# Mixture of experts on one core: 16 routed tiles of 256 tokens and 7 of 128 in place of 23 of 256

## The chip, the core and the metric

One core of a Trainium2 chip runs the whole program. The time is the device time in microseconds (us) of one execution; the number compared is the median of several executions. Lower is better.

## The reference

x has 8 x 256 tokens of width 256. First comes cross-attention: LayerNorm, 8 heads of 64 against 120 context rows for each batch, an output projection with bias, scaled by tanh(g_xattn) and added to x. Then a mixture of experts over the N = 2048 tokens:

```
h      = layernorm(x)
scores = softmax(h @ gate_w)                    # 8 experts
w, e   = top_2(scores); w = w / sum(w)
y      = sum over the token's two experts of w * (silu(h @ w_gate[e]) * (h @ w_up[e])) @ w_down[e]
y     += (silu(h @ ws_gate) * (h @ ws_up)) @ ws_down     # shared expert, every token
out    = x + tanh(g_ffn) * y
```

w_gate and w_up are 256 x 512 per expert, w_down 512 x 256, all in fp32.

## The kernel before

**Precision.** Every fp32 operand is split into a high part (fp32r) and the low remainder, and every product is three matmuls: high x high, high x low, low x high (PASSES, line 23; `product`, line 1181). A split is therefore a pair of operations, a cast on ScalarE (high) and a subtraction on VectorE or GpSimd (low), for weights as well as for tokens and hidden values. In the trace the subtractions of VectorE carry line 806, those of GpSimd line 577.

**Tiles.** After attention the feed-forward part runs over 31 tiles. Tiles 0 to 7 (SHARED) put 256 tokens each through the shared expert. Tiles 8 to 30 (ROUTED = 23) put 256 gathered rows each through one expert. A token has two rows, so there are 4096, and each expert's rows are padded to a multiple of 256; 23 tiles are enough for any routing. The rows lie in a DRAM buffer `xg`, filled by 32 indirect DMAs of GpSimd (line 572) once VectorE has worked out each row's slot (`pieces`, lines 1031 to 1087: softmax and first choice; second choice; `bases_and_slots`; `owners`, which writes the table `etab` of the expert of each tile). A row carries its token's number and its weight in two extra columns.

**One tile on TensorE** (`tile`, line 1377): the token rows of the next tile are transposed (`rows_in`, 4 transposes); half 1 of the gate and up products of this tile (`gate_up`, 24 matmuls); half 0 of the down product (`down`, 12 matmuls); half 0 of gate and up of the next tile (24); half 1 of down (12). So 72 matmuls of 256 columns and 4 transposes. In `gate_up` the weights are the stationary operand and 256 tokens stream through; in `down` 128 hidden columns of tokens are stationary and 256 columns of w_down stream.

**The other engines, per routed tile.** ScalarE (line 757): the cast of the transposed rows, two silus, two casts of the hidden values, and the casts of the four weight groups (gate/up half 0 and 1, 128 x 1024 each, down half 0 and 1, 128 x 512 each). VectorE (line 1112): the subtraction for the rows, the weight groups 3 and 0, two products silu x up (`hidden`), two subtractions of the hidden values (`hidden_low`), and the scaling of the result by the row's weight (`weigh`, two halves, line 1109). GpSimd (line 586): the subtractions of the weight groups 1 and 2 of the next tile, a wait until the previous tile's rows have been added, a copy of the two extra columns (`copy_meta`, line 584), then two indirect DMAs that add the result's rows into `out` (line 600). SyncE (line 428) loads the rows of the tile after next.

**Order.** Each engine works in its program order; semaphores join them (tx_* for rows, w_hi and w_lo for the weight groups, gu_done, silu_ready, h_* for hidden values, d_done and y_ready for the result, s_added for the additions in DRAM). Most are count-up semaphores, as in

```
pe.wait_ge(w_lo[h], cuts(t, routed))
pe.wait_ge(tx_lo, t + 1)
pe.wait_ge(h_lo, t * 2 + h - 1)
```

Gate and up weights, down weights and hidden values have one buffer per half, rows and results two. The index of a routed tile's expert is loaded into a register of each engine from `etab` (`expert`, line 262). On GpSimd, ScalarE, VectorE and TensorE the routed tiles run in a hardware loop of two tiles.

## Time and profile before

| | |
|---|---|
| median of 3 runs | 472.86 us (472.0 to 473.83) |
| the profiled execution's own time | 475.04 us |
| its span, first to last instruction | 473.3 us |
| PE matmul busy | 429.4 us (91%) |
| PE weight loads busy | 420.9 us (89%) |
| VectorE, ScalarE, GpSimd busy | 304.1, 269.4, 285.3 us |
| mean granted TensorE clock | 0.977 |

The span lies 1.74 us below the profiled execution's own time, and that execution lies 2.2 us above the median of the runs. PE is the matmul row, PEld the weight loads that overlap it, DVE VectorE, ACT ScalarE, POOL GpSimd, SPq the DMA-issuing queue of SyncE. An engine's name with a q (ACTq) marks what its sequencer does, which is not counted as busy.

### The profile page before, as it was taken

The numbers are of one execution on the slowest core, as the hardware profiler recorded it, in microseconds if no ns is written. First come the engines' busy times: TensorE is split into PE (matmuls) and PEld (weight loads), VectorE is DVE, ScalarE is ACT, GpSimd is POOL, SyncE is SP. The second block draws the span as 40 slices with busy tenths as digits, with TensorE's granted clock in tenths as the row PEclk, the third lists the DMA queues.
The fourth block names the chain that finished last, engine by engine and source line by source line (L and its number), as shares of the span: only waits on it lengthen the run. The fifth ranks groups of instructions, "written<-read, shape, count | busy, mean of one in ns | idle before, by whom it ended". The sixth has DMA issues, their size and how long they took to land.

```text
span 473.3 us, 10440 instructions
## 1 busy us (share of the span) xinstructions
PE 429.4 (91%) x3544; PEld 420.9 (89%) x3544; DVE 304.1 (64%) x529; ACT 269.4 (57%) x612; POOL 285.3 (60%) x250
## 2 busy tenths in 40 slices
PE   0769989999999888899989999999999999999980
PEld 0659989989989888899989999999999999999980
DVE  5566587787776665775435765765765765765750
ACT  1346856847748765523325666676676666666540
POOL 7204406515324262067763488888888888888872
PEclk9967999999999999999999999999999999999996
DMA  5999910010000002879873233333343333333232
GB/s 165 250 359 286 244 49 23 2 38 22 0 24 1 24 24 71 286 243 287 295 270 112 68 56 56 61 62 56 61 61 56 64 58 56 65 57 57 45 38 30
DMA packets 41846, 48.28 MB, mean 102 GB/s; under 512 B 3324, under 2 KB 35516, under 8 KB 41820
## 3 DMA queue, kind: packets, MB, share of 16 engines
q1 hardware_dynamic: 33548, 37.55, 27.6%
q0 software_dynamic: 8272, 10.39, 13.8%
q8 instruction: 15, 0.25, 0.2%
q14 instruction: 11, 0.09, 0.1%
HBM read 27.14 MB, written 20.79 MB: 101 GB/s over the span
## 4 chain that ended last, share of the span: by engine, by line
PE 65%; DMA 12%; issue 7%; DVE 6%; ACT 4%; POOL 2%; SPq 2%; POOLq 1%; DVEq 0%; ACTq 0%
PE psum L1185 45%; PE psum L1372 14%; DMA out_dram<-ys 6%; DMA xr<-in_L_xattn_Wv_dram 4%; ACT prob L655 3%; PE psum L1291 2%; DVE pT L806 2%; PE psum L1238 1%; POOL out_dram L600 1%; PE psum L1276 1%; PE psum L1167 1%; DVE stats L891 1%; DMA out_dram<-ys,meta 1%; DMA xin<-xg 1%; PE psum L1267 1%
## 5 line engine op out<-in xcount | busy, mean ns | idle before, releaser
L1185 PE MATMUL psum<-tx,wgu 128*128 128x256 f32 x1488 | 187.4, 282 | 2.7 <-issue 1.9
L1185 PEld LDWEIGHTS psum<-tx,wgu 128*128 128x128 f32 x1488 | 178.6, 188 | 3.4 <-issue 2.5
L600 POOL DMA_INDIRECT out_dram<-ys,meta x46 | 89.0, 1934 | 29.9 <-DVE ys L1109 19.3
L1372 PE MATMUL psum<-wdn,hs 128*128 128x256 f32 x744 | 96.6, 279 | 2.3 <-DVE hs L806 1.5
L1372 PEld LDWEIGHTS psum<-wdn,hs 128*128 128x128 f32 x744 | 90.9, 188 | 2.5 <-issue 2.5
L694 ACT ACTIVATE hid<-psum 128x512 f32<-128x512 f32 x62 | 37.1, 599 | 92.4 <-PE psum L1185 92.4
L922 DVE TENSOR_TENSOR psum<-hid,psum 128x512 f32<-128x512 f32 x62 | 43.0, 694 | 67.9 <-ACT hid L694 67.6
L577 POOL TENSOR_TENSOR wgu<-raw,wgu 128x1024 fp32r<-128x1024 f32 x23 | 67.5, 2934 | 7.6 <-ACT wgu L686 7.6
L475 POOL TENSOR_TENSOR prob<-prob,rden 128x960 f32<-128x960 f32 x16 | 28.7, 1792 | 60.9 <-DVE rden L861 60.6
L806 DVE TENSOR_TENSOR hs<-psum,hs 128x512 fp32r<-128x512 f32 x62 | 42.5, 686 | 21.6 <-ACT hs L698 21.6
L686 ACT CAST wgu<-raw 128x1024 fp32r (+1 forms) x48 | 50.0, 1047 | 0.0
L655 ACT ACTIVATE prob<-psum,mx 128x120 f32<-128x120 f32 x128 | 44.5, 399 | 2.6 <-DVE mx L856 2.6
L698 ACT CAST hs<-psum 128x512 fp32r<-128x512 f32 x62 | 36.5, 588 | 13.3 <-DVE psum L922 12.0
L577 POOL TENSOR_TENSOR wdn<-raw,wdn 128x512 fp32r<-128x512 f32 x23 | 41.0, 1781 | 0.0
L572 POOL DMA_INDIRECT xg<-xr,pos x32 | 31.0, 969 | 11.4 <-issue 11.4
L1185 PE MATMUL psum<-xT,wq_s 128*128 128x256 f32 x192 | 29.1, 309 | 3.5 <-issue 3.5
L655 ACT ACTIVATION_READ_ACCUMULATOR prob<-psum,mx 128x1 f32 x128 | 31.3, 245 | 0.0
L1185 PEld LDWEIGHTS psum<-xT,wq_s 128*128 128x128 f32 x192 | 27.1, 214 | 4.0 <-issue 3.7
L686 ACT CAST wdn<-raw 128x512 fp32r (+1 forms) x48 | 30.3, 637 | 0.0
L806 DVE TENSOR_TENSOR wgu<-raw,wgu 128x1024 fp32r<-128x1024 f32 x24 | 29.2, 1215 | 0.0
L690 ACT CAST tx<-psum 128x512 fp32r<-128x512 f32 x31 | 18.3, 592 | 14.2 <-issue 7.1
L668 ACT CAST pT<-psum 120x1024 fp32r<-120x1024 f32 x16 | 15.9, 1035 | 16.6 <-PE psum L1238 16.6
(148 smaller groups left out, 623.6 us busy)
## 6 DMA issues: line engine op xcount, KB each, us to landing
xg<-pad SPq DMA_DIRECT2D x23, 258.0 KB, 7.5
xin<-xg SPq DMA_DIRECT2D x23, 258.0 KB, 2.8
...
```

Source lines behind the costliest of these rows:

```text
L475: nc.gpsimd.tensor_tensor(prob[:, j], prob[:, j], rden[:, j].unsqueeze(2).to_broadcast([P, HEADS, M]), ALU.mult).then_inc(norm_ready, 1)
L572: pool.indirect_dma_start(out=xg, out_offset=bass.IndirectOffsetOnAxis(ap=pos[:, k, j:j + 1], axis=0), in_=xr[k][:, j, :], in_offset=None) ...
L577: nc.gpsimd.tensor_tensor(group_split(g, LO), group_raw(e, g), f32(group_split(g, HI)), ALU.subtract).then_inc(w_lo[g], 1)
L600: pool.indirect_dma_start(out=out, out_offset=bass.IndirectOffsetOnAxis(ap=meta[:, p, j, 0:1].bitcast(U32), axis=0), in_=ys[:, p, j], in_o ...
L655: i = nc.scalar.activation(prob[:, j, h], sc[:, h // 4, h % 4], ACT.Exp, bias=mx[:, j, h:h + 1], accum_out=den[:, j, h:h + 1])
L686: nc.scalar.copy(group_split(g, HI), group_raw(e, g)).then_inc(w_hi[g], 1)
L694: nc.scalar.activation(hid[:, h], GATE[h], ACT.Silu).then_inc(silu_ready, 1)
L698: nc.scalar.copy(flat(hs[h][:, HI]), UP[h]).then_inc(h_hi, 1)
L806: nc.vector.tensor_tensor(dst, src, hi, ALU.subtract).then_inc(done, 1)
L922: nc.vector.tensor_tensor(UP[h], hid[:, h], UP[h], ALU.mult).then_inc(h_ready, 1)
L1185: i = nc.tensor.matmul(dst, lhs(a, k), rhs(c, k), start=(n == 0 and u == 0), stop=(n == len(ks) - 1 and u == 2))
L1372: i = nc.tensor.matmul(YB[j], hs[h][:, a, m, j * P:(j + 1) * P], wdn[h][:, c, m], start=(h == 0 and m == 0 and u == 0), stop=(h == 1 and m ...
```

## The change

Each expert's rows now fill 128-row blocks: as many 256-row tiles as fit, and at most one 128-row tile for the rest. The 23 routed tiles are 16 wide and 7 narrow ones. The narrow ones stand at places 2, 5, 8, 11, 14, 17 and 22 of the routed order, that is, they are tiles 10, 13, 16, 19, 22, 25 and 30.

- In a narrow tile the 128 tokens are stationary in `gate_up` and 256 weight columns stream: 12 matmuls per half instead of 24. The hidden values come out with tokens on the partitions, so `turn_hidden` transposes them (2 transposes per half) before `down`, which has 6 matmuls per half.
- TensorE's order: `rows_in` runs two tiles ahead (after the first half of `down`); in a narrow tile both halves of `down` come after `gate_up` of the next tile.
- GpSimd subtracts one weight group only, group 0 of the tile after next, into a second buffer (`wgu_other`) on even routed tiles; groups 1, 2 and 3 are VectorE's. The extra columns come by a DMA of their own from `xg`, eight buffers deep, in place of `copy_meta`.
- `expert` is called ahead of every weight group, not once per tile, and takes a fixed place of `etab`.
- `bases_and_slots` and `owners` have more steps, for the two sorts of tile.
- All loops over tiles are unrolled. `xg` has 39 blocks of 128 rows in place of 46.

```diff
+BLOCKS = N * TOP // P + E - 1
+NARROW = E - 1
+WIDE = (BLOCKS - NARROW) // 2
+ROUTED = WIDE + NARROW
 TILES = SHARED + ROUTED
+NARROW_AT = [*range(2, 3 * NARROW - 3, 3), ROUTED - 1]
 SLOT_STEPS = 2 + 2 * 4
...
+def group_split(g, part, t=0):
+    if g == 0 and t >= SHARED and (t - SHARED) % 2 == 0:
+        return wgu_other[:, part]
     return (wgu[g] if g < 2 else wdn[g - 2])[:, part]
+def gate_up_weights(t, h):
+    return wgu_other if h == 0 and t >= SHARED and (t - SHARED) % 2 == 0 else wgu[h]
...
+def slot_rows(t):
+    rows_of = xg[first_row(t):first_row(t) + blocks(t) * P].rearrange("(j q) c -> q j c", q=P)
+    sp.dma_start(xin[:, t % 2, 0:blocks(t)], rows_of[:, :, 0:H]).then_inc(x_loaded[t % 2], 16)
+    sp.dma_start(meta[:, t % METAS, 0:blocks(t)], rows_of[:, :, IDC:RW]).then_inc(x_loaded[t % 2], 16)
...
+for t in range(SHARED, TILES):
+    if exists(t + 2):
+        split_low(t + 2, 0)
+    if t > SHARED:
+        pool.wait_ge(s_added, added(t - 1))
+    pool.wait_ge(x_loaded[t % 2], routed_loads(t))
+    pool.wait_ge(y_ready, t + 1)
+    for j in range(blocks(t)):
+        pool.indirect_dma_start(
+            out=out,
...
+def split_high(t, g):
+    e = expert(act, t) if routed(t) else E
+    nc.scalar.copy(group_split(g, HI, t), group_raw(e, g)).then_inc(w_hi[g], 1)
...
 def silu(t, h):
     act.wait_ge(gu_done, t * 2 + h + 1)
+    n = blocks(t) * R
+    nc.scalar.activation(hid[:, h, 0:n], GATE[h][:, 0:n], ACT.Silu).then_inc(silu_ready, 1)
 def hidden_high(t, h):
+    if h == 0 and narrow(t - 1):
+        act.wait_ge(d_done, t * 2 - 1)
+    if narrow(t):
+        act.wait_ge(ht_done, 2 * sum(narrow(u) for u in range(t)) + h + 1)
+        nc.scalar.copy(hs[h][:, HI, :, 0:P], HTB[h].rearrange("p (m n) -> p m n", n=P)).then_inc(h_hi, 1)
...
+def split_next(t, g):
+    if routed(t + 1):
+        if g > 1:
+            act.wait_ge(d_done, t * 2 + g - 1)
+        split_high(t + 1, g)
+def tile(t):
+    if t == 0:
         act.wait_ge(shifted, 1)
         nc.scalar.activation(score[:], shift[:], ACT.Exp).then_inc(expd, 1)
+        rows_high(2)
+        act.wait_ge(d_done, 1)
+        hidden_high(1, 0)
+        return
+    silu(t, 1)
+    if t == SHARED - 1:
+        rows_high(SHARED)
+    if narrow(t):
+        hidden_high(t, 0)
+    split_next(t, 1)
+    if narrow(t):
+        if exists(t + 2):
+            split_high(t + 2, 0)
+        hidden_high(t, 1)
+        if exists(t + 1):
+            silu(t + 1, 0)
+        split_next(t, 2)
+        if exists(t + 2):
+            rows_high(t + 2)
     else:
         hidden_high(t, 1)
+        if t == 1:
+            act.wait_ge(prefix_done, 1)
+            nc.scalar.copy(flat(inside[:]), BE[:, 0:T * E])
+            nc.scalar.copy(flat(total[:]), BE[:, T * E:2 * T * E]).then_inc(counts_ready, 1)
+        split_next(t, 2)
+        if exists(t + 2) and t not in (SHARED - 2, SHARED - 1):
+            rows_high(t + 2)
+        if routed(t + 2) and not narrow(t + 1) and t >= SHARED - 1:
+            split_high(t + 2, 0)
+        if exists(t + 1):
             silu(t + 1, 0)
+        if t == SHARED - 1:
+            rows_high(SHARED + 1)
+        if routed(t + 2) and narrow(t + 1):
+            split_high(t + 2, 0)
+    if exists(t + 1) and not narrow(t + 1):
         hidden_high(t + 1, 0)
...
+    then(V.tensor_tensor(square[:], tokens_e[:].unsqueeze(1).unsqueeze(3).to_broadcast([P, 2, E, E]),
+                         count_r[:].unsqueeze(2).to_broadcast([P, 2, E, E]), ALU.is_gt))
     then(V.tensor_reduce(tiles_e[:], square[:], AX.X, ALU.add))
+    then(V.tensor_tensor(tiles_e[:, 1], tiles_e[:, 1], tiles_e[:, 0], ALU.subtract))
+    then(V.tensor_tensor(square2[:], more[:].unsqueeze(1).to_broadcast([P, 2, E, E]),
+                         tiles_e[:].unsqueeze(2).to_broadcast([P, 2, E, E]), ALU.mult))
     then(V.tensor_reduce(base_e[:], square2[:], AX.X, ALU.add))
+    wide_before, wide_own = base_e[:, 0], tiles_e[:, 0]
+    then(V.tensor_tensor(over[:, 0:1], base_e[:, 0, 0:1], tiles_e[:, 0, 0:1], ALU.add))
+    V.tensor_scalar(limit[:], wide_own, float(R), None, ALU.mult)
+    then(V.tensor_scalar(base_w[:], wide_before, float(R), None, ALU.mult))
+    then(V.tensor_scalar(over[:, 1:2], over[:, 0:1], 2.0, -2.0 * WIDE, ALU.mult, ALU.add))
+    then(V.tensor_scalar(over[:, 1:2], over[:, 1:2], 0.0, None, ALU.max))
+    then(V.tensor_scalar(place[:], base_e[:, 1], over[:, 1:2], None, ALU.add))
+    V.tensor_scalar(spill[:], place[:], float(NARROW) - 0.5, None, ALU.is_gt)
+    V.tensor_scalar(over[:, 0:1], over[:, 0:1], float(R), None, ALU.mult)
+    then(V.tensor_scalar(full[:], place[:], float(P), float(WIDE * R), ALU.mult, ALU.add))
+    then(V.tensor_scalar(square2[:, 0, 0], full[:], over[:, 0:1], -1.0, ALU.subtract, ALU.mult))
+    then(V.tensor_tensor(square2[:, 0, 0], square2[:, 0, 0], spill[:], ALU.mult))
+    then(V.tensor_tensor(full[:], full[:], square2[:, 0, 0], ALU.add))
+    then(V.tensor_tensor(full[:], full[:], limit[:], ALU.subtract))
+    then(V.tensor_tensor(full[:], full[:], base_w[:], ALU.subtract))
     dve.wait_ge(slot_step, SLOT_STEPS)
+    then(V.tensor_tensor(beyond[:], slot[:], limit[:].unsqueeze(1).to_broadcast([P, T, E]), ALU.is_ge))
+    V.tensor_tensor(slot[:], slot[:], base_w[:].unsqueeze(1).to_broadcast([P, T, E]), ALU.add)
+    then(V.tensor_tensor(beyond[:], beyond[:], full[:].unsqueeze(1).to_broadcast([P, T, E]), ALU.mult))
+    then(V.tensor_tensor(slot[:], slot[:], beyond[:], ALU.add))
     for k in range(TOP):
         i = V.tensor_tensor(picked[k][:], sel[k][:], slot[:], ALU.mult)
     then(i)
 def owners():
...
+def split_next(t, g):
+    if routed(t + 1):
+        split_low(t + 1, g)
+def tile(t, between=None):
+    if t == SHARED - 1:
         dve.wait_ge(etab_ready, 1)
         for e in range(E):
             dve.wait_ge(s_raw[e], 48)
+    if t > 0:
+        hidden(t, 1)
+    if t == SHARED - 1:
+        rows_low(SHARED)
+    if narrow(t):
+        hidden_low(t, 0)
+    split_next(t, 1)
+    if t > 0:
+        hidden_low(t, 1)
+    if exists(t + 2) and not narrow(t) and t not in (SHARED - 2, SHARED - 1):
+        rows_low(t + 2)
+    if between:
+        between()
+    if not narrow(t):
+        split_next(t, 2)
+    if exists(t + 1) and t > 0:
+        hidden(t + 1, 0)
+    if exists(t + 2) and narrow(t):
+        rows_low(t + 2)
+    if t == SHARED - 1:
+        rows_low(SHARED + 1)
+    if routed(t):
+        weigh(t)
+    else:
+        weigh_shared(t)
+    if narrow(t):
+        split_next(t, 2)
+    if exists(t + 1) and not narrow(t + 1):
+        hidden_low(t + 1, 0)
+    split_next(t, 3)
+for t in range(TILES):
+    tile(t, pieces[2 * t] if 2 * t < len(pieces) else None)
+    if 2 * t + 1 < len(pieces):
+        pieces[2 * t + 1]()
...
+def turn_hidden(t, h):
+    pe.wait_ge(h_ready, t * 2 + h + 1)
+    if h == 0:
+        pe.wait_ge(counts_ready, 1)
+    else:
+        pe.wait_ge(y_ready, t)
+    for m in range(KD // 2):
+        i = nc.tensor.transpose(HTB[h][:, m * P:(m + 1) * P], hid[:, h, m * P:(m + 1) * P], ident[:])
+    i.then_inc(ht_done, 1)
...
+def tile(t):
+    if t > 0:
+        gate_up(t, 1)
+    if t == SHARED - 1:
+        rows_in(SHARED)
+    if narrow(t):
+        turn_hidden(t, 0)
+    else:
+        down(t, 0)
+        if t == 1:
+            count_prefixes()
+        if exists(t + 2) and t not in (SHARED - 2, SHARED - 1):
+            rows_in(t + 2)
+    if exists(t + 1) and t > 0:
+        gate_up(t + 1, 0)
+    if t == SHARED - 1:
+        rows_in(SHARED + 1)
+    if narrow(t):
+        turn_hidden(t, 1)
+        down(t, 0)
+        if exists(t + 2):
+            rows_in(t + 2)
+    down(t, 1)
+for t in range(TILES):
+    tile(t)
```


## Rows read from the trace of the kernel before

**Rows 1.** Busy by window: length, PE, PEld, DVE, ACT, POOL, clock, DMA, GB/s

```profile
300.00:340.00 40.00, 40.00 (x346) 40.00 (x345) 25.52 (x40) 25.89 (x42) 35.33 (x23) 1.00 0.39 59
```

**Rows 2.** Timeline of tile 13: weight loads, one silu (start, length, engine, line)

```profile
304.19 0.46 PEld L1291 LDWEIGHTS psum<-ident,xin 128*128 128x128 f32 x4
...
304.61 2.87 PEld L1185 LDWEIGHTS psum<-tx,wgu 128*128 128x128 f32 x24
...
307.42 1.47 PEld L1372 LDWEIGHTS psum<-wdn,hs 128*128 128x128 f32 x12
...
307.73 0.60 ACT L694 ACTIVATE hid<-psum 128x512 f32<-128x512 f32 x1 [1.33 <-PE psum L1185]
...
308.81 2.88 PEld L1185 LDWEIGHTS psum<-tx,wgu 128*128 128x128 f32 x24
...
313.04 0.45 PEld L1291 LDWEIGHTS psum<-ident,xin 128*128 128x128 f32 x4
```

**Rows 3.** Timeline, GpSimd in tile 13, one VectorE split, and the first routed split

```profile
255.99 2.43 POOL L577 TENSOR_TENSOR wgu<-raw,wgu 128x1024 fp32r<-128x1024 f32 x1 [2.13 <-ACT wgu L686]
...
306.08 1.22 DVE L806 TENSOR_TENSOR wgu<-raw,wgu 128x1024 fp32r<-128x1024 f32 x1
...
306.37 2.37 POOL L600 DMA_INDIRECT out_dram<-ys,meta  x1 [0.91 <-DVE ys L1109]
...
310.06 2.97 POOL L577 TENSOR_TENSOR wgu<-raw,wgu 128x1024 fp32r<-128x1024 f32 x1
```

**Rows 4.** Groups by line and shape: ScalarE and VectorE in the tiles (busy, mean ns | idle)

```profile
L686 ACT CAST wgu<-raw 128x1024 fp32r x46 | 47.9, 1040 | 0.0
...
L694 ACT ACTIVATE hid<-psum 128x512 f32<-128x512 f32 x62 | 37.1, 599 | 92.4 <-PE psum L1185 92.4
...
L806 DVE TENSOR_TENSOR hs<-psum,hs 128x512 fp32r<-128x512 f32 x62 | 42.5, 686 | 21.6 <-ACT hs L698 21.6
...
L690 ACT CAST tx<-psum 128x512 fp32r<-128x512 f32 x31 | 18.3, 592 | 14.2 <-issue 7.1 <-DMA raw<-in_L_ffn_w_down_dram 4.1 <-PE psum L1291 3.0
```

**Rows 5.** Timeline, a ScalarE copy of 128 columns

```profile
199.64 0.27 ACT L774 COPY inside<-psum 128x128 f32<-128x128 f32 x1 [1.27 <-PE psum L1359]
```

**Rows 6.** Line 264, ScalarE's queue: address work, register loads (ns min/median/max)

```profile
L264 ACTq FUSED_REGOPS  x66: 46/152/168, 244.4 to 446.7; - x66
...
L264 ACTq TENSOR_LOAD <-etab x46: 273/281/488, 243.8 to 446.4; - x46
```

**Rows 7.** Timeline, routing on VectorE to the first routed rows

```profile
192.38 0.29 DVE L1035 TENSOR_REDUCE small<-score 128x16 f32<-128x128 f32 x1 [0.29 <-ACT score L767]
...
194.23 0.46 PEld L1291 LDWEIGHTS psum<-ident,xr 128*128 128x128 f32 x4
...
201.83 0.40 DVE L1058 TENSOR_REDUCE tokens_e<-total 128x8 f32<-128x128 f32 x1
...
203.47 0.19 DVE L1064 TENSOR_SCALAR tiles_e<-base_e 128x8 f32<-128x8 f32 x1
...
206.46 1.15 POOL L572 DMA_INDIRECT xg<-xr,pos  x1 [1.97 <-issue]
...
245.97 0.96 POOL L572 DMA_INDIRECT xg<-xr,pos  x1 [0.30 <-issue]
...
250.39 0.98 SPq L387 DMA_DIRECT2D xin<-xg  x2
...
253.55 0.42 PEld L1291 LDWEIGHTS psum<-ident,xin 128*128 128x128 f32 x4 [0.48 <-DMA xin<-xg]
```

**Rows 8.** Timeline, the end of the program

```profile
458.98 1.56 POOL L600 DMA_INDIRECT out_dram<-ys,meta  x1 [0.31 <-issue]
...
462.43 0.88 DVE L1109 TENSOR_SCALAR ys<-psum,meta 128x256 f32<-128x256 f32 x2 [1.80 <-DMA out_dram<-ys,meta]
...
464.11 1.55 POOL L600 DMA_INDIRECT out_dram<-ys,meta  x1 [3.58 <-DVE ys L1109]
...
465.97 1.55 POOL L600 DMA_INDIRECT out_dram<-ys,meta  x1 [0.31 <-issue]
```

399 lines of the change are left out of this document (158 added, 241 removed).

## The prediction, written before the changed kernel was run

> **What bounds the kernel now.** I read the busy time by window first. In the routed part TensorE and its weight loads are busy for all 40.00 us of a 40 us stretch, at a granted clock of 1.00 (the 2.4 GHz level), while VectorE has 25.5, ScalarE 25.9 and GpSimd 35.3 us [rows 1]. Then the timeline of one tile: the reader should see that each weight-load block starts where the last one stopped. 24 matmuls take 307.42 - 304.61 = 2.81 us and 12 take 308.81 - 307.42 = 1.39 us, 117 ns each; the 4 transposes take 0.42 us, 105 ns each; the tile takes 313.04 - 304.19 = 8.85 us, which is 72 x 0.117 + 0.42 [rows 2]. So TensorE sets the pace by itself, with no gap, and GpSimd runs close behind it. Two stretches are not of this kind. Before the routed part a chain VectorE, 32 indirect DMAs, load of the first rows decides when tile 8 can be transposed [rows 7]. After the last product VectorE, GpSimd and a DMA end the program [rows 8].
>
> **The tiles on TensorE.** A narrow tile has 36 matmuls of the same shape and 6 transposes: 36 x 0.117 + 6 x 0.105 = 4.84 us, 4.01 less than now. I take 117 ns for the narrow `gate_up` as well: operands change places, but 128 x 128 stationary and 256 moving columns stay, and `down`, in which tokens are already stationary, runs at the same pace. I write D(t) for the end of tile t on TensorE, and count from `rows_in(8)` at 253.55 to D(29), which by 8.85 us per tile after 313.04 is 454.7: 201.1 us. The narrow tiles 10, 13, 16, 19, 22 and 25 take 6 x 4.01 = 24.1 off, and half 0 of tile 30's `gate_up`, with 12 matmuls fewer, 1.4. Together -25.5 us, if nobody is late.
>
> **What is late next.** I follow the queues through a wide tile t whose successor is narrow, from D(t-1) = 0. ScalarE sees a product about 0.3 us after the weight loads end (307.42 to 307.73) [rows 2]. Its queue is: silu (0.60) from 3.1, cast of group 1 (1.04 [rows 4]), cast of the hidden values, of group 2 and of the rows (0.59, about 0.63, 0.59), silu of the narrow tile, then cast of group 0 of tile t+2 (1.04); the figure for group 2 is half of a weight cast and a fixed part. A 256-column operation lies between 0.27 us for 128 columns and 0.60 for 512 [rows 4, 5], 0.38 by a straight line. The sum is 3.1 + 0.60 + 1.04 + 0.59 + 0.63 + 0.59 + 0.38 + 1.04 = 8.0 us. GpSimd's subtraction takes 2.43 us where nothing is before it (2.97 where the record begins under an indirect DMA) [rows 3]: 10.4, with hand-offs 10.6. TensorE wants that group after gate_up 2.81, down 1.40, transposes 0.42, narrow gate_up 1.40, down 1.40, narrow gate_up 1.40 and two transposes 0.21: 9.0. It idles 1.6 us. Part of this shows earlier, at down(t,1): the cast of the hidden values is behind that of group 1 and ends at 5.3, their subtraction on VectorE behind that of group 1 (4.8 to 6.0), so it ends near 6.7; TensorE is there at 6.0. The idle times don't add, since TensorE waits for group 0 anyway. After the narrow tile, VectorE has to scale its result and subtract rows, group 2 and hidden values (0.69 for each 512 columns [rows 4]) before down(t+2,0), about 3.2 us of work after D(t+1) against 2.81 us of gate_up: 0.4 to 0.5 idle. That is 2.1 per narrow tile.
>
> GpSimd can be blocked besides. An indirect DMA that starts 0.29 us after a VectorE subtraction of two SBUF operands (306.08, 1.22 us) takes 2.37 us, one with VectorE out of the way 1.55 [rows 3, 8]: it waits until that subtraction is over. VectorE gets such subtractions for groups 1, 2 and 3 now, in place of 0 and 3, and group 3 (about 0.7 us) can fall on GpSimd's. I add half of it: 2.5 us per narrow tile, 15 us for six. The ends are 0 and 3.8 us (2.1, all of 0.7, and 1.0 for register loads, below).
>
> The Trainium skill (SBUF — State Buffer, Who interferes with whom) calls the port pair of VectorE and GpSimd an exclusive lock, the loser waiting for the whole instruction. The trace agrees, with its 0.82 us. By that rule either engine may be the loser; if VectorE is, it has room here and the sum would be 13 us in place of 15.
>
> The same skill (VectorE: DVE Perf Modes, The TRN2 errata) speaks against halving operands: every ScalarE and VectorE instruction has a fixed cost. For 256 columns on ScalarE from PSUM its formula gives (172 + 256) / 1.2 = 357 ns, an estimate from that page; this leaves the sum as it is.
>
> **GpSimd's own pace** becomes easy: 2.43 for one subtraction, 0.80 from y_ready to the first indirect DMA [rows 8], 2.37 + 0.31 + 1.55 for two [rows 3, 8]: 7.5 us in a wide tile, 4.8 in a narrow one, against 22.5 us for two wide and one narrow on TensorE. The copy of the extra columns goes; the DMA in its place is asked for two tiles ahead, so I cost it at nothing. Were it slow, it would hold `rows_in`, as both count on one semaphore. In a wide tile before a wide one I find every hand-over at least 0.7 us early, and cost nothing. A register load is 0.28 us plus 0.15 for the address [rows 6], 0.43, with hand-overs 0.47; ScalarE has two at the head of a tile now and gets four, one ahead of each weight group. Of the two now, 0.9 us, only 0.34 is seen as waiting (7.1 us in 21 waits) [rows 4]: the rest runs behind the operation before it. Each new one follows an operation of 0.6 us or a wait for TensorE, and I take 0.
>
> **The routing chain gets longer, and nothing hides it.** First, `rows_low(2)` now precedes softmax on VectorE. rows_in(2) is moved ahead of 12 matmuls, so it starts at 194.23 - 1.40 = 192.8; transposes and hand-over 0.7, cast 0.59, subtraction 0.69: VectorE begins its reduction at 195.0, not 192.38 [rows 7]: +2.6. The first half of down of tile 1 then waits 2 us as well. Second, before `bases_and_slots` now stand the cast of tile 1's hidden values and `rows_low(3)`: I work out 205.3 for its start, not 201.83, +3.5 in all. Third, 13 more steps that wait for each other and 6 that don't. A small step lasts 0.19 us [rows 7], about 0.2 with its hand-over, a step of 128 columns 0.3, and two unwaited ones count as one: +3.5. The first scatter moves from 206.46 to 213.5. The 31 that follow come every 1.27 us (206.46 to 245.97 in 31 steps), so nothing is made up. The first xin load goes from 250.39 to about 257.5, and with the second DMA per tile and the stores ahead of it on SyncE's queue `rows_in(8)` from 253.55 to 261.2: +7.6 us. TensorE doesn't get there earlier than 258.6, since the longer `bases_and_slots` holds hidden(2,0) and so down(2,0). Ends: +4 (only the steps), +10 (SyncE's queue of stores slips too). The ScalarE stall that held TensorE for 1.6 us near 245 goes, and gains nothing, since the rows come later.
>
> **The end.** Now: D(29) = 454.7 to 473.3, 18.6 us. After: result 29 is scaled at +1.2, its second indirect DMA starts 0.80 + 1.55 + 0.6 later and is seen done 3.46 us after that (458.98 to 462.43) [rows 8]; the narrow tile's own result is ready earlier, and waits for it: +7.6. Then 0.80 + 1.55 and the closing 5.8 (467.5 to 473.3): 15.8. That is -2.8.
>
> **Sum.** 473.3 + 7.6 - 25.5 + 15 - 2.8 = 467.6, or -5.7 us. The profiled execution's own time of 475.04 would be 469.3; its median of runs, 2.2 lower, gives 472.86 - 5.7 = 467.2. I say 467.
>
> **Rivals.**
> *No idle per narrow tile.* If ScalarE and GpSimd keep up, only the chain is paid: 467 - 15 + 2 = 454. For it: GpSimd loses a subtraction per tile, and on the average no engine has more than TensorE. Against it: the order on ScalarE, which puts group 0 behind the narrow silu. 0.2.
> *All is given back at the narrow tiles.* If group 3 on VectorE delays GpSimd each time and the next wide tile is late by a further 0.5 us, idle is 3.7 us: 467 + 6 x 1.2 = 474, no change. 0.17.
> *Register loads on the path; slower.* Place: ScalarE ahead of groups 1, 2 and 0. If each load is issued only when the operation before it is over, three of 0.47 us come on top of 2.5 in each narrow tile (6 x 1.4 = 8.4), and each of 16 wide tiles, which has 0.7 us to spare, loses 0.2 (0.47 on ScalarE, 0.47 on VectorE): 3.2. 467 + 11.6 = 479. It decides from idle times of (25.5 + 2.8 - 7.6) / 6 = 3.4 us per narrow tile. Against it: more than half of the loads' time is hidden now. 0.13.
> Unrolling I cost at nothing: the shared tiles and the last three are unrolled already, and the instructions per tile are of the same number. That the change does less than it says I can rule out: the counts of matmuls follow from its loops.
>
> **Numbers.** Forecast 467, 0.5, its own range 462 to 472. The range that holds 8 in 10 leaves out the slower rival and the better half of the first: 454 to 475. Measurements of this kernel tell 0.5% (2.4 us) from no change. Faster than 470.5: 0.44 of the forecast's 0.5, all of the first rival: 0.64. Within: 0.05 and most of the second: 0.2. Slower: 0.16.
>
> **What would show it.** Right: narrow tiles with 36 matmuls at 117 ns; TensorE waiting 1 to 2 us ahead of half 0 of the wide tile after each narrow one, released by GpSimd; first scatter at 213, `rows_in(8)` near 261; D(29) near 452. Wrong: matmuls of the narrow kind above 117 ns, TensorE idle in wide tiles, a granted clock below 1.00 in the routed part, or a first scatter before 209.

## The result, and the profile after

The changed kernel takes 470.61 us (median of 16 runs, 468.46 to 471.77), the kernel before 473.31 us in as many runs beside it: a ratio of 0.9946 (95% interval 0.9927 to 0.9966), or -2.6 us (-3.5 to -1.6). The forecast was -5.7.

The profiled execution of the changed kernel has a span of 470.0 us, 3.3 less than before. Read it by the prediction's steps. First the busy time in the same 40 us of the routed part, with the columns of [rows 1]:

```profile
300.00:340.00 40.00, 37.38 (x306) 36.30 (x305) 29.62 (x47) 26.59 (x43) 25.97 (x13) 1.00 0.31 49
```

GpSimd fell from 35.3 to 26.0 us and the weight loads, which had filled all 40.00, to 36.3: TensorE now waits for 3.7 us of 40, at an unchanged granted clock of 1.00. The timeline of the weight loads says where (start, length, line, what it loads; in brackets the idle time ahead of it and what ended it). It is one cycle, wide tile 12, narrow tile 13, wide tile 14:

```profile
302.06 2.95 PEld L1257 LDWEIGHTS psum<-tx,wgu 128*128 128x128 f32 x24
304.93 1.49 PEld L1458 LDWEIGHTS psum<-wdn,hs 128*128 128x128 f32 x12
306.37 0.46 PEld L1363 LDWEIGHTS psum<-ident,xin 128*128 128x128 f32 x4
306.80 1.49 PEld L1257 LDWEIGHTS psum<-wgu,tx 128*128 128x128 f32 x12
309.03 1.49 PEld L1458 LDWEIGHTS psum<-wdn,hs 128*128 128x128 f32 x12 [0.74 <-issue]
...
312.97 2.90 PEld L1257 LDWEIGHTS psum<-tx,wgu_other 128*128 128x128 f32 x24 [0.83 <-POOL wgu_other L606]
...
321.17 1.49 PEld L1458 LDWEIGHTS psum<-wdn,hs 128*128 128x128 f32 x12 [0.23 <-issue]
...
327.12 2.94 PEld L1257 LDWEIGHTS psum<-tx,wgu 128*128 128x128 f32 x24
```

Take three things from it. First, the gaps: 0.74 us ahead of the second half of tile 12's down product, 0.83 ahead of half 0 of tile 14's `gate_up`, released by GpSimd, 0.23 ahead of `down` of tile 14. Second, the pace. 24 matmuls take 304.93 - 302.06 = 2.87 us and 12 take 306.37 - 304.93 = 1.44, 119.5 ns each; before it was 2.81 and 1.39, 117 ns [rows 2]. Third, the narrow `gate_up` is not slower by itself: 12 of its matmuls take 1.45 us at 310.45, as the 12 of `down` do.

Now the stages, each from the start of a weight-load block in the timeline. The two blocks that bound the routed loop after the change:

```profile
260.97 0.42 PEld L1363 LDWEIGHTS psum<-ident,xin 128*128 128x128 f32 x4 [0.51 <-DMA meta<-xg]
...
453.90 1.50 PEld L1257 LDWEIGHTS psum<-wgu,tx 128*128 128x128 f32 x12
```

| | before | after | measured | predicted |
|---|---|---|---|---|
| start of `rows_in(8)` | 253.55 | 260.97 | +7.4 | +7.6 |
| from there to D(29) | 201.3 | 192.9 | -8.4 | -25.5 + 15 = -10.5 |
| D(29) to the span's end | 18.5 | 16.1 | -2.4 | -2.8 |
| span | 473.3 | 470.0 | -3.3 | -5.7 |

D(29) before is 454.83, the start of the block that follows it. VectorE's and GpSimd's steps on the way to the first routed rows, the answer to [rows 7]:

```profile
194.18 0.28 DVE L1076 TENSOR_REDUCE small<-score 128x16 f32<-128x128 f32 x1
...
203.96 0.39 DVE L1100 TENSOR_REDUCE tokens_e<-total 128x8 f32<-128x128 f32 x1
...
211.11 0.25 DVE L1140 CAST pos<-slot_f 128x16 uint32<-128x16 f32 x2
```

The first reduction is 1.8 us later than before (192.38), where 2.6 was worked out; the start of `bases_and_slots` is 2.1 later (201.83), where 3.5 was; then 7.15 us of small steps follow to the slots. The first scatter (one of the 32 indirect DMAs that fill `xg`) starts at 212.39, 8.4 us after that start where it was 4.6: the steps add 3.8, and 3.5 was worked out. That is 5.9 us later than before, and `rows_in(8)` is 7.4 later. The DMA that releases it is the added one (`meta<-xg`), but that SyncE's longer queue adds the remaining 1.5 us isn't shown: from the first scatter to `rows_in(8)` it is 48.6 us here and 47.1 before, and 47.3 and 47.5 in the runs early and once, which have the same order of work there.

Two things the forecast did not have. The first transposes of the router's rows (`psum<-ident,xr`) start at 160.61 after and at 161.48 before, though nothing ahead of them was to change: 0.9 us of the stage before `rows_in(8)` is such scatter, and without it the chain is 8.3 us longer, not 7.4. And while TensorE waits for the longer steps its granted clock falls: 0.83 in the stretch from 205 to 225 us, where the kernel before has 1.00 and is busy throughout (weight loads 15.5 of 20 us against 20.0). At `rows_in(8)` TensorE still waits 0.51 us for the DMA, so this does not set the end of the stage, but by no more than that.

So two of the three stages came near what was worked out. The routed loop, between 260.97 and 453.90, is where the forecast failed, and what the experiments take apart.

### The profile page after: what moved, and what is told of

Its sections match the earlier page's. It is cut to its first block, busy times and chain, and to the rows that moved or that the text cites. A ratio compares the mean times of both kernels' runs of the same rounds, so it can differ in the third digit from the quotient of the medians.

```text
span 470.0 us, 9550 instructions
## 1 busy us (share of the span) xinstructions
PE 414.5 (88%) x3306; PEld 401.2 (85%) x3306; DVE 315.6 (67%) x568; ACT 266.7 (57%) x611; POOL 233.5 (50%) x196
## 4 chain that ended last, share of the span: by engine, by line
PE 66%; DVE 12%; ACT 8%; DMA 4%; issue 4%; POOL 3%; ACTq 1%; POOLq 0%; SPq 0%; DVEq 0%
PE psum L1257 45%; PE psum L1458 13%; DMA out_dram<-ys 3%; ACT prob L662 3%; PE psum L1363 2%; DVE pT L839 2%; POOL wgu L606 2%; POOL wgu_other L606 2%; DVE xn L861 1%; PE psum L1310 1%; ACT wgu L694 1%; PE psum L1348 1%; PE psum L1239 1%; DMA meta<-xg 1%; DVE stats L924 1%
## 5 line engine op out<-in xcount | busy, mean ns | idle before, releaser
L1257 PE MATMUL psum<-tx,wgu 128*128 128x256 f32 x960 | 123.5, 285 | 2.6 <-POOL wgu L606 2.0
L1257 PEld LDWEIGHTS psum<-tx,wgu 128*128 128x128 f32 x960 | 118.5, 192 | 3.6 <-POOL wgu L606 2.7
L705 ACT ACTIVATE hid<-psum 128x512 f32<-128x512 f32 (+1 forms) x62 | 34.2, 552 | 61.1 <-PE psum L1257 60.5
L606 POOL TENSOR_TENSOR wgu_other<-raw,wgu_other 128x1024 fp32r<-128x1024 f32 x12 | 31.8, 2652 | 34.9 <-ACT wgu_other L694 34.9
L839 DVE TENSOR_TENSOR hs<-psum,hs 128x512 fp32r<-128x512 f32 (+1 forms) x62 | 38.6, 623 | 13.5 <-ACT hs L712 8.3
L606 POOL TENSOR_TENSOR wgu<-raw,wgu 128x1024 fp32r<-128x1024 f32 x11 | 29.1, 2642 | 23.4 <-ACT wgu L694 23.4
L839 DVE TENSOR_TENSOR wdn<-raw,wdn 128x512 fp32r<-128x512 f32 x46 | 35.4, 769 | 5.0 <-ACT wdn L694 3.7
L694 ACT CAST wdn<-raw 128x512 fp32r x46 | 28.6, 622 | 15.8 <-PE psum L1458 9.1
L694 ACT CAST wgu<-raw 128x1024 fp32r x34 | 35.4, 1050 | 3.4 <-issue 2.7
L1257 PE MATMUL psum<-tx,wgu_other 128*128 128x256 f32 x192 | 24.8, 285 | 1.7 <-POOL wgu_other L606 1.7
```

The costliest lines, as they stand in the source:

```text
L606: nc.gpsimd.tensor_tensor(group_split(g, LO, t), group_raw(e, g), f32(group_split(g, HI, t)), ALU.subtract).then_inc(w_lo[g], 1)
L694: nc.scalar.copy(group_split(g, HI, t), group_raw(e, g)).then_inc(w_hi[g], 1)
L705: nc.scalar.activation(hid[:, h, 0:n], GATE[h][:, 0:n], ACT.Silu).then_inc(silu_ready, 1)
L839: nc.vector.tensor_tensor(dst, src, hi, ALU.subtract).then_inc(done, 1)
L1257: i = nc.tensor.matmul(dst, lhs(a, k), rhs(c, k), start=(n == 0 and u == 0), stop=(n == len(ks) - 1 and u == 2))
```

## The experiments

Times are medians; each ratio is against the kernel before, run on the same chip in the same session, so compare ratios with one another, not microseconds. The changed kernel's is 0.9946. Of the profiles I quote the length of a cycle (wide, wide, narrow), which depends on nothing ahead of the loop. By the prediction's terms a cycle with no gap at 117 ns a matmul is 2 x 8.85 + 4.84 = 22.54 us. The changed kernel's is 327.12 - 302.06 = 25.06. Its 180 matmuls cost 180 x 2.3 ns = 0.41 us more than at 117 ns (2.3 ns is the loss over `gate_up` and `down` together: the starts of successive weight loads in the routed loop lie 116.6 ns apart before, 119.0 after, on the mean), and the rest, 2.1 us, is waiting: the three gaps printed are 1.80, and each hides another 0.1 (a block's length ends some 0.07 us behind the next one's start where nothing waits).

### Why are all matmuls slower? Where operands start in SBUF

The instruction stream of a wide tile is what it was, the clock is, and even the 24 matmuls of a shared tile that start at 253.23, ahead of all routed work, take 2.87 us. What did change for them is in no line of the diff that speaks of TensorE: `count_r` grew by 32 bytes, `meta` and `xin` changed size, and every buffer behind them moved. Modulo 512, the weights start at byte 480 before and at 0 after (`wgu_other` at 128), the rows `tx` at 0 in both, the hidden values at 32 before and 128 after. (These are the allocator's addresses.) I tried it from both ends.

**moved**: the kernel before, with unused tensors that bring its operands to where the change put them.

```diff
+        sb("space1", [P, 8])
...
+        sb("space2", [P, 120])
...
+        sb("space3", [P, 24])
```

They stand behind `ident`, ahead of `tx` and ahead of `hid`.

> The kernel before, all of its work unchanged, with three unused tensors (32, 480 and 96 bytes per partition) so that the gate/up and down weights, the rows and the hidden values start at the same byte within 512 bytes as in the changed kernel (weights 0 in place of 480, hidden values 128 in place of 32, rows 0 as before). Theory 'placement': the pace of 256-column matmuls in the tiles goes from 117.1 ns to the 119.5 ns of the changed kernel; some 2200 of them are in the tiles, so the time rises by about 5 us (1.1%). Theory 'unrolled code or this chip on that day': nothing changes, ratio within 0.3% of 1, 24 matmuls stay at 2.81 us.

477.06 us, a ratio of 1.0085 (1.0053 to 1.0118): slower by 4.0 us for nothing but unused bytes.

```profile
303.73 2.93 PEld L1188 LDWEIGHTS psum<-tx,wgu 128*128 128x128 f32 x24
306.59 1.49 PEld L1375 LDWEIGHTS psum<-wdn,hs 128*128 128x128 f32 x12
308.01 2.94 PEld L1188 LDWEIGHTS psum<-tx,wgu 128*128 128x128 f32 x24
310.88 1.25 PEld L1375 LDWEIGHTS psum<-wdn,hs 128*128 128x128 f32 x10
```

24 matmuls take 2.87 us (308.01 to 310.88), as in the changed kernel. From `rows_in(8)` to D(29) it takes 456.63 - 251.83 = 204.8 us, 3.5 more than before. The loop has 22 tiles of 72 matmuls and 48 more of tile 7 behind `rows_in(8)`, 1632 in all, and at 118.8 ns in place of 116.6 (mean distance of weight loads) they cost 3.6.

**placed**: the changed kernel with such tensors, so that weights start at 480 and hidden values at 32 again.

```diff
+        sb("space1", [P, 120])
...
+        sb("space2", [P, 8])
...
+        sb("space3", [P, 104])
...
+        sb("space4", [P, 112])
```

> The changed kernel, all of its work unchanged, with four unused tensors so that weights, rows and hidden values start at the same byte within 512 bytes as in the kernel before (weights 480, the second buffer of group 0 too, hidden values 32). Theory 'placement': 24 matmuls take 2.81 us again in place of 2.87; some 1980 matmuls after 190 us give 4.5 to 5 us, so the time falls from 470.6 to about 466. Theory 'unrolled code or chip': 2.87 us stays and the time too.

466.48 us, 0.9855 (0.982 to 0.989), 4.3 us under the changed kernel. The pace is back at 2.81 to 2.84 us for 24. From `rows_in(8)` to D(29) it is 448.76 - 257.52 = 191.2 us, 10.0 less than the kernel before, where 10.5 was predicted. Against the changed kernel the loop gains only 1.7 us. Its 1404 matmuls at 2.3 ns less would give 3.2:

```profile
305.18 1.44 PEld L1462 LDWEIGHTS psum<-wdn,hs 128*128 128x128 f32 x12 [0.75 <-issue]
309.11 2.87 PEld L1261 LDWEIGHTS psum<-tx,wgu_other 128*128 128x128 f32 x24 [0.88 <-POOL wgu_other L610]
317.27 1.45 PEld L1462 LDWEIGHTS psum<-wdn,hs 128*128 128x128 f32 x12 [0.30 <-issue]
330.01 1.44 PEld L1462 LDWEIGHTS psum<-wdn,hs 128*128 128x128 f32 x12 [0.75 <-issue]
```

The cycle is 330.01 - 305.18 = 24.83, 0.23 shorter and not 0.41: the two later gaps grew. The gaps of the whole loop add up to 12.6 us in the changed kernel and 13.8 here. A faster engine that still has to wait for the same chain waits longer. The rest is that the pace is not wholly back: weight loads lie 117.0 ns apart on the mean, 2.0 less than after and not 2.4, and those of the narrow `gate_up`, whose operands have changed places, 118.1.

The rest of the 4.3 us lies outside the loop, most of it ahead, where single executions with the same order of work differ by up to 2.4 us (`rows_in(8)` at 253.55 before, 251.17 in the run fixed_before). Most of that difference is there before the feed-forward part begins. The first transposes of the router's rows start at 161.48 and 158.89 in these two, and at 160.61 and 158.40 in the changed kernel and in placed. It goes with TensorE's granted clock over the first 160 us, which single executions get differently: 158.5 to 159.8 in three at 0.99, 158.4 to 159.5 in three at 0.98, 160.5 to 160.9 in five at 0.97, 161.5 in the one at 0.96. So a `rows_in(8)` of one execution can't be compared with another's to better than this.

**pace** asks whether matmuls by themselves depend on it: nothing of the reference is computed, only groups of matmuls run whose operands start at different bytes.

```diff
+for k in range(24): nc.tensor.matmul(begin(n, k), st[:, (k % 8) * 256 + s:(k % 8) * 256 + s + 128],
+                                     mv[:, (k % 6) * 256 + m:(k % 6) * 256 + m + 256], ...)
```

> The disputed cost by itself: nothing of the reference, 60 groups of 24 matmuls each (128 x 128 stationary, 256 columns moving, fp32r as in the experts), where only the start bytes of the two operands in SBUF differ, modulo 512, in six places of the moving operand and ten of the stationary one. My theory (the pace depends on where operands start): groups between 2.75 us (114 ns a matmul) and 2.87 us (119.5 ns) by the start bytes, repeatable within 0.01 us, and those with both at a multiple of 512 or 128 not among the fastest. The rival (the pace differs by contention with other engines' accesses in SBUF and the placement only shifts that): all groups alike within 0.01 us, near 2.75.

The 60 groups take 2.80 to 2.88 us, mean 2.84, and none the 2.75 that was expected of the fastest. So they are not alike, but neither (480,0) nor (0,0) was among the pairs: the two buffers themselves start at byte 128. Undecided, hence a second one.

**pace2**: groups of 96, at the kernels' own pairs.

> The matmul's pace by itself once more, nothing of the reference, in groups of 96 matmuls (128 x 128 stationary, 256 columns moving, fp32r) with the start bytes that the kernels have, modulo 512: stationary and moving at (0,0) as after the change, (480,0) as before it, (128,0), (32,0), (480,480), (0,480), (32,32), (480,32), each twice, first with the other engines idle, then with ScalarE copying and VectorE and GpSimd subtracting in SBUF. The run pace had groups of 24 from 2.80 to 2.88 us, the same ten values in the same order where the moving operand's start had moved by 256 bytes, and a mean of 2.84. My theory (start bytes alone): (480,0) takes 11.25 us, (0,0) 11.45, in both phases. Rival one (the start bytes matter by whom else they meet): alike in the quiet phase, apart by over 1% in the busy one. Rival two (it isn't the operands of the matmul but the placement of what the other engines read and write): alike in both phases.

```profile
27.11 11.59 PEld L85 LDWEIGHTS psum<-mv,st 128*128 128x128 f32 x96
38.63 11.28 PEld L86 LDWEIGHTS psum<-mv,st 128*128 128x128 f32 x96
49.84 11.46 PEld L87 LDWEIGHTS psum<-mv,st 128*128 128x128 f32 x96
```

L85 has its operands at (0,0), L86 at (480,0): 38.63 - 27.11 = 11.52 us against 49.84 - 38.63 = 11.21, 120.0 and 116.8 ns a matmul. Every pair repeats within 0.02 us. From 208.7 to 390 us the other engines work, as the windows show (columns of [rows 1]):

```profile
100.00:140.00 40.00, 40.00 (x347) 40.00 (x346) 0.00 (x0) 0.00 (x0) 0.00 (x0) 1.00 0.01 1
220.00:260.00 40.00, 40.00 (x340) 40.00 (x340) 39.59 (x13) 38.82 (x38) 39.06 (x13) 1.00 0.01 1
...
400.00:440.00 40.00, 40.00 (x341) 40.00 (x340) 39.10 (x27) 0.00 (x0) 10.06 (x4) 1.00 0.01 1
```

and there (0,0) takes 11.51 and 11.51 us and (480,0) 11.21 and 11.20. Both rivals fall: it is neither contention nor what other engines touch. The start bytes of the matmul's own two operands set its pace.

**pace3** maps it, 96 pairs in groups of 48.

> A map of the matmul's pace over start bytes, nothing of the reference: groups of 48 matmuls (128 x 128 stationary, 256 columns moving, fp32r), the moving operand starting at 0, 32 and 512 modulo 1024, the stationary one at each of 0, 32, ... 992. In the run pace2 what decided was, in seven of eight pairs, the distance of the two starts modulo 512: 0 gave 119.9 ns a matmul, 480 gave 116.8, 32 gave 118.2, 128 gave 118.6; and (480,32), at a distance of 448, 113.4. Theory one (the distance alone decides): the three rows of the map are the same curve, shifted by 32 and by 512, lowest at a distance of 448. Theory two (where each operand lies decides too): the rows differ by over 0.5% at equal distances, and 113.4 is reached only for some starts of the moving operand.

Start-to-start times divided by 48, by the distance (start of the stationary operand less start of the moving one) modulo 256 bytes:

| distance | 0 | 32 | 64 | 96 | 128 | 160 | 192 | 224 |
|---|---|---|---|---|---|---|---|---|
| ns per matmul | 119.9 | 118.3 | 117.8 | 117.4 | 118.5 | 119.7 | 117.8 | 117.8 |

All 96 groups lie within 0.3 ns of this row but the first of the second curve (117.1 at 224): theory one, with a period of 256 and not 512, and the lowest time not at 448 (192 here) as it said but at 96. The 60 groups of pace agree with the row within 1.4 ns (a group of 24 is read to 0.4). It gives the changed kernel's `gate_up` well: 0 for the weights `wgu` (119.9; measured 119.5) and 128 for `wgu_other`, which reads 118.5 ns by the map and takes 312.97 to 315.82 = 2.85 us for 24, 118.7 ns.

It gives the kernel before less well. `gate_up` had 480 - 0, that is 224: 117.8 by the map, 116.8 for this pair in pace2, 2.81 / 24 = 117.1 in the kernel. `down` had 32 - 480, that is 64: 117.8 by the map, 116.3 on the mean in the loop; after, it has 128: 118.5, and 118.6 on the mean. So the distance alone gives 2.1 of `gate_up`'s 2.4 ns and 0.7 of `down`'s 2.3. And (480,32) took 113.4 ns in pace2, where the map has 117.8. The two runs differ in how the operands walk through the buffers (eight and six steps of 1 KB in pace2, seven and six in pace3), but the walk alone isn't it: in pace, which also walks in eight and six, the eight pairs at that distance took 117.5 to 117.9. What makes 113 ns is left open, and a kernel with it wasn't tried.

### What do the gaps at the narrow tiles wait for?

**early** moves ScalarE's cast of group 0 to the front, ahead of group 1, and on VectorE the hidden values ahead of group 1, in the wide tile before a narrow one.

```diff
+                ahead = routed(t) and narrow(t + 1)
+                if ahead:
+                    if exists(t + 2):
+                        split_high(t + 2, 0)
+                    hidden_high(t, 1)
                 split_next(t, 1)
...
```

> The changed kernel with another order in the six wide tiles that stand before a narrow one: ScalarE casts group 0 of the tile after next directly behind its first silu, then the hidden values, then group 1; VectorE takes the hidden values ahead of group 1. Theory of the prediction: the cast ends at 4.75 us from the tile's start in place of 8.0, GpSimd has group 0 ready by about 8.7, before TensorE wants it at 9.1; of about 2.1 us idle per narrow tile (0.75 ahead of the wide tile's second half of down, 0.8 to 1.1 ahead of group 0, 0.25 behind the narrow tile) 1.5 go, 9 us in all, so 461.5. Rival: GpSimd is still busy with the indirect DMAs until 6.2 and group 1 now comes late, so that 0.5 to 1 us per narrow tile stays: 465 to 468.

471.37 us, 0.9962 (0.9936 to 0.9988), nothing gained; it reaches neither of the two expectations. The wait for GpSimd is gone and another stands in its place. The timeline of VectorE, GpSimd and the weight loads:

```profile
279.99 2.77 DVE L843 TENSOR_TENSOR wgu<-raw,wgu 128x1024 fp32r<-128x1024 f32 x1 [0.46 <-ACT wgu L694]
...
278.69 2.98 POOL L606 TENSOR_TENSOR wgu<-raw,wgu 128x1024 fp32r<-128x1024 f32 x1
...
282.81 1.36 PEld L1265 LDWEIGHTS psum<-wgu,tx 128*128 128x128 f32 x11 [1.68 <-DVE wgu L843]
```

VectorE's subtraction for group 1 begins inside GpSimd's for group 0 and takes 2.77 us in place of 1.23. It ends 1.09 us after GpSimd's does, close to its own full time. It stood still until GpSimd had finished, and TensorE waits 1.68 us for it. The gap ahead of the wide tile's second half of `down` (0.74) is gone too, as the prediction's account of it has it: there VectorE's subtraction of the hidden values stood behind that of group 1.

**mid** puts the cast of group 0 behind group 1 and the hidden values, not ahead of them, and VectorE's subtraction of group 2 behind `weigh`.

```diff
                     hidden_high(t, 1)
+                    if routed(t) and narrow(t + 1) and exists(t + 2):
+                        split_high(t + 2, 0)
...
-                if not narrow(t):
+                if not narrow(t) and not narrow(t + 1):
                     split_next(t, 2)
...
```

> The changed kernel with two moves in the wide tile that stands before a narrow one: ScalarE rounds half 0 of the tile after the next right behind the high part of that tile's hidden rows, ahead of half 2 and of the rows, and VectorE's subtraction for half 2 goes behind its weighing. My theory: the wait of 0.75 to 1.08 us ahead of half 0 of the wide tile after each narrow one is ScalarE's order; half 0 is then ready some 8.9 us after the cycle's start, before TensorE asks for it (9.05 to 9.8), and the idle time falls from 2.1 to 1.05 us in each of 6 cycles: -6 us against the changed kernel, a ratio of 0.983 against the kernel before. The rival, by the last run: the port that GpSimd and VectorE share is what limits; another of their subtractions is stretched from 1.2 to 2.8 us, the stall stands before another half, and the time stays at that of the changed kernel within 1.5 us (0.993 to 0.997).

467.61 us, 0.9857 (0.981 to 0.9905).

```profile
284.08 1.48 PEld L1458 LDWEIGHTS psum<-wdn,hs 128*128 128x128 f32 x12 [0.75 <-issue]
295.67 1.49 PEld L1458 LDWEIGHTS psum<-wdn,hs 128*128 128x128 f32 x12 [0.51 <-issue]
308.55 1.49 PEld L1458 LDWEIGHTS psum<-wdn,hs 128*128 128x128 f32 x12 [0.74 <-issue]
```

The gap ahead of group 0 is gone for good, a cycle is 308.55 - 284.08 = 24.47, 1.5 of it waiting. It gains 4.2 us and not 6: the gap behind the narrow tile grew from 0.23 to 0.51. That VectorE's group 2, which comes later here, makes it grow is argued and not tested, and mid moves two things at once. But the gap ahead of group 0 went in early as well, where group 2 stayed: the order on ScalarE was a cause, as my theory had it, and was worth less.

**fixed_expert** replaces each loaded expert index by a constant, so the tiles use the wrong experts' weights.

```diff
-            return eng.value_load(etab[0:1, n:n + 1], min_val=0, max_val=E - 1)
+            return (t - SHARED) % E
```

> The changed kernel, with each tile's expert a constant (the tile's number modulo 8) in place of the value loaded from the table into a register; so the wrong experts' weights are used, and what it computes is not the reference's. It leaves out every register load of an expert index on the three weight queues. My theory: these loads stand on queues with time to spare, 0 to -1 us. The rival of the prediction (register loads on the path, 2 or 3 times as many issues as before): -6 to -10 us, a ratio near 0.975.

464.63 us, 0.9791 (0.9741 to 0.9841): 7.3 us under the changed kernel. My theory of "0 to -1" falls. The profiled execution, the slowest of its four, gains 3.9 of span and 4.5 in the loop, and its cycles show where:

```profile
310.08 1.48 PEld L1457 LDWEIGHTS psum<-wdn,hs 128*128 128x128 f32 x12 [0.47 <-issue]
...
313.70 2.91 PEld L1256 LDWEIGHTS psum<-tx,wgu_other 128*128 128x128 f32 x24 [0.51 <-POOL wgu_other L605]
...
334.22 1.49 PEld L1457 LDWEIGHTS psum<-wdn,hs 128*128 128x128 f32 x12 [0.47 <-issue]
```

24.14 us a cycle, 0.92 less. The gap behind the narrow tile is gone, the two others are a third shorter. Two runs ask what this means: is it the loads (and not that constants spare a wait or an address), and was it there before?

**once** loads each tile's index once per engine, at the head of a tile (on ScalarE for the tile after the next, on VectorE for the next), and keeps it.

```diff
             def tile(t):
+                if t >= SHARED - 1 and routed(t + 2):
+                    loaded[t + 2] = expert(act, t + 2)
...
-                e = expert(act, t) if routed(t) else E
+                e = loaded[t] if routed(t) else E
...
```

> The changed kernel, with each tile's expert index loaded into a register once on ScalarE and once on VectorE (at the head of a tile, ScalarE's for the tile after the next, VectorE's for the next), and kept for the weight groups, in place of a load ahead of each group; what is computed is the same. With constants in place of the loads a cycle of two wide and one narrow tile took 24.1 in place of 25.1 us. My theory now: the loads ahead of the weight groups stand on ScalarE's path in the narrow tiles, so most of this comes back without touching the data: 4 to 6 us under the changed kernel, a ratio of 0.982 to 0.986 against the kernel before. The rival: the gain of the constants came from elsewhere (weights that are always ready, other addresses in the raw weights), or one load at the head costs as much as four hidden ones: within 1.5 us of the changed kernel, 0.992 to 0.997.

465.51 us, 0.983 (0.9779 to 0.9881). From `rows_in(8)` to D(29) it takes 447.52 - 260.10 = 187.4 us, 5.5 less than the changed kernel, and a cycle 24.25. The loads by kind and queue, first in the changed kernel, then in this one (duration min/median/max in ns):

```profile
L310 ACTq TENSOR_LOAD <-etab x92: 272/279/483, 258.2 to 454.2; - x92
```

```profile
L310 ACTq TENSOR_LOAD <-etab x23: 273/279/486, 257.6 to 430.9; - x23
```

Where they stood shows on ScalarE itself. The changed kernel, around narrow tile 13:

```profile
309.30 1.05 ACT L694 CAST wgu_other<-raw 128x1024 fp32r x1 [0.38 <-issue]
...
313.06 2.00 ACT L694 CAST wgu<-raw 128x1024 fp32r x2 [0.21 <-issue]
...
317.68 0.62 ACT L694 CAST wdn<-raw 128x512 fp32r x1 [0.47 <-issue]
```

and the same three in once, with no idle time ahead:

```profile
306.81 1.04 ACT L696 CAST wgu_other<-raw 128x1024 fp32r x1
...
310.58 2.01 ACT L696 CAST wgu<-raw 128x1024 fp32r x2
...
314.66 0.62 ACT L696 CAST wdn<-raw 128x512 fp32r x1
```

"issue" is idle time in which the engine waited for nothing that the profile shows: that it is the register load ahead of the cast follows from once, which takes away the loads ahead of these casts and with them the idle time.

**fixed_before** uses a constant expert in the kernel before, so that it computes with the weights of expert 3 in every routed tile.

```diff
-            return eng.value_load(etab[0:1, bass.ds(t - SHARED, 1)], min_val=0, max_val=E - 1)
+            return 3
```

> The kernel before, with the constant 3 in place of every expert index loaded from the table; it uses the wrong experts' weights, so what it computes is not the reference's. It asks whether the register loads were hidden before the change. My theory: with 23 wide tiles ScalarE has time to spare, and the loads cost 0 to 1 us: 472.5 to 473.5, a ratio of 0.998 to 1.0. The rival: they cost before what they cost after, some 6 us (0.987), and then they are no cost of the change.

472.71 us, 0.9975 (0.9946 to 1.0005), and from `rows_in(8)` to D(29) 452.39 - 251.17 = 201.2 us against 201.3: nothing. The loads were hidden before the change (the time alone would allow up to 2.6 us, the loop 0.1), and became a cost with it. The change made two things of it: ScalarE loads 92 times in place of 46 [rows 6], and TensorE now has waits that late work of ScalarE lengthens. Which of the two counts for more isn't separated.

### The longer routing chain, and all together

**route** puts `rows_low(2)` behind softmax and `rows_low(3)` behind the slots, so that they no longer hold up the chain.

```diff
-                if exists(t + 2) and not narrow(t) and t not in (SHARED - 2, SHARED - 1):
+                if exists(t + 2) and not narrow(t) and t not in (0, 1, SHARED - 2, SHARED - 1):
...
+                if t == 0:
+                    rows_low(2)
...
+                if t == 1:
+                    rows_low(3)
```

> The changed kernel with one thing moved on VectorE: the subtraction for the rows of tile 2 comes behind softmax and first choice, that of tile 3 behind the slots, as before the change. Theory of the prediction: softmax starts about 2.6 us earlier and the slots another 0.7 us, so the first scatter goes from 212.4 to about 209.1, the first transposes of tile 8 from 261.0 to about 257.7, and the time falls by 3 us to 467.5. Rival: SyncE's stores and TensorE's own pace hold tile 8 back, the scatter comes earlier and the transposes do not; time within 1 us of the changed kernel's.

469.61 us, 0.9916 (0.9887 to 0.9945), 1.4 us under the changed kernel with overlapping intervals. The profiled execution, the fastest of its five, has `rows_in(8)` at 256.48, 4.5 us earlier, and a loop of 193.0 us as in the changed kernel. Of the 4.5, 0.8 is there at the first transposes already (159.77 against 160.61), ahead of anything that route moves. The first scatter is at 208.61, 3.8 earlier. That the chain bounds the time ahead of the loop agrees with it; its size stays uncertain.

**best** is placed, route and mid in one.

> The changed kernel with the three remedies at once: the placement in SBUF of the run placed (weights 480, hidden 32), the routing order of the run route, and the ScalarE and VectorE order of the run mid. If the three are independent, their gains against the changed kernel (4.3, 1 to 3, and 6 if my theory of mid holds) add up to 11 to 13 us: 457 to 460 us, a ratio of 0.969. If the placement's gain goes into waiting at the narrow tiles, which the window of the run placed shows in part, or the port limits, it is 463 to 466 (0.982).

462.23 us, 0.9741 (0.9693 to 0.9788). It lies between the two expectations; the first had counted mid at 6 us. With the gains as measured they add up: 0.9946 - 0.0091 - 0.0030 - 0.0089 = 0.9736. No loss by one upon another is seen, though one of 2 us would lie within the interval.

**best_once** adds the single register load.

> The run best (placement, routing order, half 0 of the tile after the next rounded ahead of half 2) with the single register load per tile of the run once. In best the idle time of a narrow tile is 0.75 ahead of the second half of the down projection before it and 0.5 ahead of one after; the loads can be in both. If they are, some 0.3 us in each place and 12 places: 3 to 4 us under best, 458 to 459 us, a ratio of 0.967. The rival: after the reorder ScalarE isn't what those two wait for, and it stays at best's 0.974.

459.99 us, 0.9715 (0.9664 to 0.9766). By the ratios this is 1.2 us less than best, under half of what was expected, and the intervals overlap. The profiles, one execution each, say that something is gained: a cycle is 23.8 us (302.69 to 326.51) in place of 24.3 (279.81 to 304.08), and the loop 184.3 in place of 186.8.

```profile
302.69 1.44 PEld L1475 LDWEIGHTS psum<-wdn,hs 128*128 128x128 f32 x12 [0.62 <-issue]
313.86 1.48 PEld L1475 LDWEIGHTS psum<-wdn,hs 128*128 128x128 f32 x12 [0.31 <-issue]
326.51 1.45 PEld L1475 LDWEIGHTS psum<-wdn,hs 128*128 128x128 f32 x12 [0.60 <-issue]
```

It is the fastest version here, 13.5 us under the kernel before and 10.9 under the changed one.

## Why the prediction was wrong

It said 467, -5.7 us, and measured was -2.6. The direction and the range held, the size did not. Its first sign of being wrong came true, matmuls of the narrow kind above 117 ns, and for all others as well.

- **The step that failed: "I take 117 ns for the narrow `gate_up` as well", and with it 117 ns for every matmul after the change.** I reasoned about shapes, and shape indeed matters little: 12 matmuls of the narrow `gate_up` take as long as 12 of the others (in placed 118.1 ns each, against 117.0 for all). But the pace of all of them went from 117 to 119.5 ns, because the change moved the operands by 32 bytes and more. The sum had no term for it. In the loop this is 1404 x 2.3 ns = 3.2 us; the run placed, which undoes it, gives 0.9855, -6.9 us, and a loop of -10.0 where -10.5 was forecast. The 1.2 us by which it exceeds the forecast's -5.7 are within its interval (-5.2 to -8.5).
- **Idle time per narrow tile: 2.5 forecast, 2.1 measured**, some 14 us in all with 1.3 ahead of tile 30. Term by term: 1.6 ahead of group 0, the part that shows earlier included (measured 0.74 + 0.83); 0.5 behind the narrow tile (0.23); 0.35 for the port (0 of TensorE's time, see below). This looks close, but it is luck, and rests on a second wrong step. "Each new one follows an operation of 0.6 us or a wait for TensorE, and I take 0" is refuted: the register loads are 0.8 of the 2.1 us (once). Without them the two first gaps are 0.59 + 0.48 and the third is gone, 1.3 us in all where my queues gave 2.1 without any load: the arithmetic was about as much too long as the loads that I left out. Which of its operations runs more beside another than I let it wasn't tried.
- **Register loads as a rival** (479 us, 0.13) had the right place, ScalarE ahead of groups 1, 2 and 0, and the wrong price: 0.8 us per narrow tile and not 1.4 on top of 2.5, and nothing in wide tiles that have no narrow neighbour.
- **No idle per narrow tile** (454): excluded; best_once, with all remedies, still waits 1.3 us a cycle (23.82 - 22.54). **All given back** (474): excluded, though with the slower pace it came within 4 us.
- **The port.** The prediction saw the collision that comes, group 3 on VectorE against GpSimd's group 0, let either engine lose, and put GpSimd's loss into the sum. VectorE is the one that loses, in each of the six cycles. Around narrow tile 13:

```profile
310.54 2.38 POOL L606 TENSOR_TENSOR wgu_other<-raw,wgu_other 128x1024 fp32r<-128x1024 f32 x1 [2.77 <-ACT wgu_other L694]
312.17 1.30 DVE L839 TENSOR_TENSOR wdn<-raw,wdn 128x512 fp32r<-128x512 f32 x1 [0.52 <-ACT wdn L694]
```

  The subtraction takes 1.30 us in place of 0.68 and ends at 313.47, 0.55 behind GpSimd's end at 312.92. VectorE then has 1.26 us of idle time ahead of its work at 316.74, and no gap of TensorE is released by it, as the prediction's sentence on VectorE as the loser says: it has room, and the sum would have been 13 in place of 15 (measured: some 14, but with the register loads in it). GpSimd's own subtraction takes 2.38 us for group 0 of tile 14 and 3.00 for that of tile 15 (316.36), against 2.43 and 2.97 before [rows 3]. In the run early VectorE loses where it has no room, 1.23 to 2.77 us. The Trainium skill (SBUF — State Buffer, Who interferes with whom) calls it an exclusive lock in which whoever starts first blocks the other for the whole instruction; the trace agrees with its 1.54 us.
- **The routing chain**: +7.4 measured, +7.6 forecast, but by other shares: the waits ahead of the new steps came to 2.1 and not 3.5, the steps to 3.8 and not 3.5, the way from the first scatter to `rows_in(8)` to 1.5 and not 0.6. And 0.9 us that this execution was earlier at 160 us is in it. That the sum is so close is luck. **The end**: -2.4 against -2.8. **GpSimd's own pace** no longer binds, as said.

What is left over for the loop: -25.5 + 3.2 + 13.9 = -8.4, and it measures -8.4. The gaps by themselves say the same as the 13.9: 20 of them add up to 12.6 us, and each hides some 0.07 more.
